# Silu of a scan's input and gate as (1 + tanh(x/2)) * x on two engines, with new estimated times in the planner

**Profile.** One profiled execution on the slowest core, in us unless ns is written; L12 is line 12 of the kernel. 1 busy time (PEld: TensorE's weight loads), 2 busy tenths in 40 slices (PEclk: granted clock), 3 DMA queues, 4 the chain that ended last, 5 costly groups with the idle time before them and its releaser, 6 DMA issues.

```text
span 3683.5 us, 45443 instructions
## 1 busy us (share of the span) xinstructions
PE 3313.8 (90%) x17537; PEld 2340.9 (64%) x17537; DVE 2111.8 (57%) x4050; ACT 1376.9 (37%) x2406; POOL 768.1 (21%) x633
## 2 busy tenths in 40 slices
PE   5768988899996998899999799889999979889998
PEld 4645554588874564468887455447887745447887
DVE  6555575647664666545765456564566455644554
ACT  1123534433332444443332344443333244453332
POOL 1013111123232220012233122001222213002331
PEclk8778888999998898889999789889999979889999
DMA  2011111012122210001111211101111122101221
GB/s 74 1 32 52 44 40 38 12 55 58 46 62 64 65 52 25 27 27 57 52 49 56 68 57 48 38 14 41 52 49 56 55 66 82 38 25 55 61 59 45
DMA packets 127433, 174.52 MB, mean 47 GB/s; under 512 B 20244, under 2 KB 90022, under 8 KB 127206
## 3 DMA queue, kind: packets, MB, share of 16 engines
q1 hardware_dynamic: 127218, 171.62, 16.0%
HBM read 147.42 MB, written 24.15 MB: 47 GB/s over the span
## 4 chain that ended last, share of the span: by engine, by line
PE 79%; DVE 9%; ACT 5%; issue 3%; DMA 1%; SPq 1%; POOL 0%; DVEq 0%; POOLq 0%; ACTq 0%
PE PS L1329 19%; PE PS L1343 19%; PE PS L983 9%; PE PS L1245 6%; PE PS L1223 4%; PE PS L1193 4%; DVE mx L1840 3%; ACT pt L1466 2%; PE PS L1104 2%; PE PS L1090 2%; PE PS L1066 2%; PE PS L1276 2%; PE PS L1257 1%; PE PS L1208 1%; PE PS L1094 1%
## 5 line engine op out<-in xcount | busy, mean ns | idle before, releaser
L1343 PE MATMUL PS<-mid,w 128*128 128x512 f32 x3072 | 782.1, 391 | 0.0
L1498 ACT ACTIVATE mid_in<-PS,eb 128x512 f32<-128x512 f32 x512 | 352.9, 690 | 992.9 <-PE PS L1329 992.8
L1343 PEld LDWEIGHTS PS<-mid,w 128*128 128x128 f32 x3072 | 579.8, 189 | 122.3
L1840 DVE TENSOR_REDUCE mx<-PS 128x2 f32<-128x308 f32 (+7 forms) x704 | 463.8, 702 | 275.9 <-PE PS L1197 168.7
L1466 ACT ACTIVATE pt<-PS 128x512 f32<-128x512 f32 (+4 forms) x1024 | 466.6, 524 | 396.2 <-PE PS L1223 240.1
L1987 DVE CAST mid<-mid_in 128x512 fp32r<-128x512 f32 x512 | 230.0, 449 | 572.2 <-ACT mid_in L1498 571.7
L1193 PE MATMUL PS<-keys,qs 96*128 96x154 bf16 (+4 forms) x1280 | 299.6, 332 | 130.3 <-issue 56.5
L1989 DVE TENSOR_TENSOR mid<-mid_in,mid 128x512 fp32r<-128x512 f32 x512 | 382.2, 746 | 17.6
L1223 PE MATMUL PS<-qs,keys 99*128 99x512 bf16 (+4 forms) x1024 | 317.2, 367 | 59.4 <-ACT pt L1466 33.8
L2116 POOL TENSOR_TENSOR w<-w_in,w 128x512 fp32r<-128x512 f32 x128 | 213.2, 1667 | 495.1 <-ACT w L1490 495.1
L1193 PEld LDWEIGHTS PS<-keys,qs 96*128 96x128 bf16 x1280 | 111.5, 109 | 280.1 <-issue 127.6
(11 more groups left out here) (250 smaller groups left out, 4907.5 us busy)
## 6 DMA issues: line engine op xcount, KB each, us to landing
w_in<-in_L_ffn_e_w SPq DMA_DIRECT2D x128, 256.0 KB, 2.8
w1a_in<-in_L_ffn_e_w SPq DMA_DIRECT2D x64, 256.0 KB, 2.6
w1b_in<-in_L_ffn_e_w SPq DMA_DIRECT2D x64, 256.0 KB, 3.0
keys<-k_store SPq DMA_DIRECT2D x48, 192.0 KB, 3.2
raw<-w_store SPq DMA_DIRECT2D x32, 256.0 KB, 3.7
oT<-w_store SPq DMA_DIRECT2D x32, 256.0 KB, 3.6
xq_store<-parts SPq DMA_DIRECT2D x16, 384.0 KB, 2.4
qs<-xq_store SPq DMA_DIRECT2D x32, 192.0 KB, 3.4
```

What stands on the lines that cost most here:

```text
L1343: m = nc.tensor.matmul(banks(use)[:, k * BANK:(k + 1) * BANK], w2[:, f, a, k * P:(k + 1) * P], mid[:, n % (LAG + 1), bb, :], start=(f == 0 ...
L1498: nc.scalar.activation(mid_in[:, n % (LAG + 1), BANK:], PS[:, 6 + n % 2, :], ACT.Gelu, bias=eb1[:, e, f:f + 1]).then_inc(gelu_made, 1)
L1840: nc.vector.tensor_reduce(mx[:, unit(b, s, n) % 2, t, j0:j0 + per], src, AX.X, ALU.max).then_inc(evicted["dve"], 1)
```

**Old kernel.**

- time, median of 3 runs: 3690.0 us (3689.73 to 3691.75)
- the profiled execution: 3684.77 us, span 3683.5 us
- mean granted TensorE clock: 0.915 of full speed
- PE busy: 3313.8 us (90%)
- DVE busy: 2111.8 us (57%)
- ACT busy: 1376.9 us (37%)
- POOL busy: 768.1 us (21%)
- the chain that ended last, by engine: PE 79%, DVE 9%, ACT 5%, issue 3%, DMA 1%

**Task.**

```python
xn = rmsnorm(x, norm_w)                      # x here is layernorm(x)
xz = xn @ in_proj_w
x_in, z = jnp.split(xz, 2, axis=-1)          # 512 channels each
x_in = jax.nn.silu(x_in)
a_mod = jax.nn.sigmoid(x_in @ A_proj_w + A_proj_b)
a_base = jax.nn.sigmoid(A_base)
B_in = x_in @ B_proj_w
C_in = x_in @ C_proj_w
y = liquid_scan(x_in, a_mod, a_base, B_in, C_in)   # h = a_t * a_base * h + b_t * x_t; y_t = sum_n h * c_t
y = (y + D * x_in) * jax.nn.silu(z)
return residual + y @ out_proj_w
```

**Change tried.** Silu(v) equals v/2 * (1 + tanh(v/2)). ScalarE now writes tanh(v/2) to the place where Silu's result went, and a new VectorE instruction adds 1 and multiplies by v from PSUM; that instruction, and no longer ScalarE's, counts as the eviction. The values so made are twice Silu; the factor is taken back by scales in instructions that are there already (`m_bc`, `m_A`, the end of `decay_far`, `m_fold`), and by one small multiplication of `Dw` at the start. `m_bc` becomes an Identity activation with a scale instead of a copy. The planner books 1.0 us of ScalarE and 1.25 us of VectorE for each of the two items in place of 2.4 us of ScalarE and a 1.3 us table (`TABLE`), so the order of all streams is laid out anew.

```diff
--- before.py
+++ after.py
@@ -59,7 +59,7 @@
          "m_U": 1.7, "m_J": 1.7, "m_y": 2.0, "m_out": 3.4, "x_turn": 1.7, "s_turn": 1.7, "r_turn": 1.7, "x_ctx": 0.5,
          "split": 1.7, "values": 1.3, "neg_rows": 0.5, "sums": 1.7, "spread": 0.6, "o_proj": 0.9, "logits": 1.6,
          "w_turn": 0.5, "e_bias": 1.7, "up": 1.35, "down": 1.35, "back": 1.7}
-OUT_US = {"m_turn": 0.9, "m_in": 2.4, "m_z": 2.4, "m_bc": 0.4, "m_A": 1.9, "m_rep": 2.5, "m_G": 0.6, "m_zT": 1.0,
+OUT_US = {"m_turn": 0.9, "m_in": 1.25, "m_z": 1.25, "m_bc": 0.4, "m_A": 1.9, "m_rep": 2.5, "m_G": 0.6, "m_zT": 1.0,
           "m_U": 1.8, "m_J": 1.0, "m_y": 0.85, "m_out": 0.7, "x_turn": 1.2, "s_turn": 1.6, "r_turn": 1.6, "x_ctx": 0.4,
           "split": 0.7, "values": 0.4, "neg_rows": 1.0, "sums": 0.3, "spread": 0.75, "o_proj": 0.75, "logits": 0.2, "w_turn": 0.7, "e_bias": 1.2, "back": 1.2}
 
@@ -195,13 +195,15 @@
             self.idle[bank] = use, done
         return done
 
-    def through(self, side, *item, after=0.0):
+    def through(self, side, *item, after=0.0, tanh=0.0):
 
 
         size = 2 if item[0] in PAIRS else 1
         yield 0.0, lambda: max(after, self.room(size))
         self.add(*item)
         self.fill(size, PE_US[item[0]], *item)
+        if tanh > 0.0:
+            self.uses[item].filled = self.clock.run("act", tanh, self.uses[item].filled)
         return self.evict(side, OUT_US[item[0]], *item)
 
 
@@ -214,8 +216,7 @@
         yield 1, done
         done = yield from self.through("act", "m_turn", b, q)
         yield 1, done
-        done = yield from self.through("act", "m_in", b, q)
-        self.clock.run("act", TABLE)
+        done = yield from self.through("dve", "m_in", b, q, tanh=1.0)
         yield 4, done
         yield from self.through("act", "m_bc", b, q)
         yield 2, 0.0
@@ -226,8 +227,7 @@
         for stage in range(4):
             done = self.work("dve", 2.7, "m_decay", b, q, stage, after=done)
             yield 2.5, done
-        done = yield from self.through("act", "m_z", b, q)
-        self.clock.run("act", TABLE)
+        done = yield from self.through("dve", "m_z", b, q, tanh=1.0)
         yield 2, done
         done = self.work("dve", 1.4, "m_fold", b, q, 0, after=done)
         yield 1.5, done
@@ -872,6 +872,7 @@
 
         x_in, out_stored = [sems("x_low_in", 2), sems("x_high_in", 2)], sems("out_stored", 2)
         m_eps, m_rsq, m_xs_made = sem("m_eps"), sem("m_rsq"), sem("m_xs_made")
+        x_tanh, z_tanh = sem("x_tanh"), sem("z_tanh")
         zx_made, p7_made, w_made, folded = sem("zx_made"), sem("p7_made"), sem("w_made"), sem("folded")
         scanned, j_made, yz_made = sem("scanned"), sem("j_made"), sem("yz_made")
 
@@ -1384,13 +1385,14 @@
                 if quarter(b, q) >= 2:
                     act.wait_ge(yz_made, group(b, q, 0) - KI // KP)
                 nc.scalar.activation(flat(xin2[:, q % 2]), banks(uses["m_in", b, q]),
-                                     ACT.Silu).then_inc(evicted["act"], 1)
+                                     ACT.Tanh, scale=0.5).then_inc(x_tanh, 1)
 
             def m_bc(b, q):
                 wait_full("m_bc", b, q)
                 if quarter(b, q) > 0:
                     wait_evicted(act, "m_rep", *divmod(quarter(b, q) - 1, NQ))
-                nc.scalar.copy(bcs, banks(uses["m_bc", b, q])[0:2 * N, 0:TQ]).then_inc(evicted["act"], 1)
+                nc.scalar.activation(bcs, banks(uses["m_bc", b, q])[0:2 * N, 0:TQ], ACT.Identity,
+                                     scale=0.5).then_inc(evicted["act"], 1)
 
             def m_A(b, q):
                 wait_full("m_A", b, q)
@@ -1398,13 +1400,13 @@
                 act.wait_ge(folded, quarter(b, q))
                 for c in range(KI):
                     m = nc.scalar.activation(th[:, c, :], banks(uses["m_A", b, q])[:, c * TQ:(c + 1) * TQ],
-                                             ACT.Tanh, bias=w_m["Ab_half"][:, c:c + 1], scale=0.5)
+                                             ACT.Tanh, bias=w_m["Ab_half"][:, c:c + 1], scale=0.25)
                 m.then_inc(evicted["act"], 1)
 
             def m_z(b, q):
                 wait_full("m_z", b, q)
                 act.wait_ge(zx_made, quarter(b, q) + 1)
-                nc.scalar.activation(flat(th[:]), banks(uses["m_z", b, q]), ACT.Silu).then_inc(evicted["act"], 1)
+                nc.scalar.activation(flat(th[:]), banks(uses["m_z", b, q]), ACT.Tanh, scale=0.5).then_inc(z_tanh, 1)
 
             def m_zT(b, q):
                 wait_full("m_zT", b, q)
@@ -1560,6 +1562,7 @@
                 nc.vector.tensor_copy(ident_bf[:], ident[:]).then_inc(const_made, 1)
                 nc.vector.tensor_copy(masks_bf[:], masks[:]).then_inc(const_made, 1)
                 dve.wait_ge(mamba_w, 16 * len(m_loads))
+                own.step(nc.vector.tensor_scalar(w_m["Dw"], w_m["Dw"], 0.25, None, ALU.mult))
                 dve.wait_ge(tabU_turned, 1)
                 chained(nc.vector.memset(flat(tabU[:]), 0.0))
                 for h in range(2):
@@ -1646,6 +1649,19 @@
                 nc.vector.tensor_tensor(by_place(CG, None), by_place(src[0:N, TQ:2 * TQ], None),
                                         by_place(gC[:], NC), ALU.mult).then_inc(evicted["dve"], 1)
 
+            def m_in(b, q):
+
+                x2 = flat(xin2[:, q % 2])
+                dve.wait_ge(x_tanh, quarter(b, q) + 1)
+                nc.vector.scalar_tensor_tensor(x2, x2, 1.0, banks(uses["m_in", b, q]), ALU.add,
+                                               ALU.mult).then_inc(evicted["dve"], 1)
+
+            def m_z(b, q):
+
+                dve.wait_ge(z_tanh, quarter(b, q) + 1)
+                nc.vector.scalar_tensor_tensor(flat(th[:]), flat(th[:]), 1.0, banks(uses["m_z", b, q]), ALU.add,
+                                               ALU.mult).then_inc(evicted["dve"], 1)
+
             def m_decay(b, q, stage):
                 Q, s = quarter(b, q), q % 2
                 a, F, Dv = chunks(th[:]), chunks(F2[:, s]), chunks(zx[:])
@@ -1697,7 +1713,8 @@
                 own.step(times(F[:, :, 3], F[:, :, 2], a[:, :, 3], ALU.mult))
                 wait_evicted(dve, "m_in", b, q)
                 own.settle()
-                nc.vector.tensor_tensor(flat(zx[:]), flat(zx[:]), flat(xin2[:, s]), ALU.mult).then_inc(zx_made, 1)
+                nc.vector.scalar_tensor_tensor(flat(zx[:]), flat(zx[:]), 0.5, flat(xin2[:, s]), ALU.mult,
+                                               ALU.mult).then_inc(zx_made, 1)
 
             def m_fold(b, q, stage):
                 s = q % 2
@@ -1705,7 +1722,8 @@
                 dve.wait_ge(zx_made, quarter(b, q) + 1)
                 own.settle()
                 if stage == 0:
-                    own.step(nc.vector.tensor_tensor(flat(F2[:, s]), flat(F2[:, s]), flat(th[:]), ALU.mult))
+                    own.step(nc.vector.scalar_tensor_tensor(flat(F2[:, s]), flat(F2[:, s]), 0.5, flat(th[:]),
+                                                            ALU.mult, ALU.mult))
                     return
                 for c in range(KI):
                     m = nc.vector.scalar_tensor_tensor(xin2[:, s, c, :], xin2[:, s, c, :], w_m["Dw"][:, c:c + 1],
@@ -2020,7 +2038,7 @@
                 dst = flat(X[:, b % 2, c * HT:(c + 1) * HT, :])
                 nc.vector.tensor_tensor(dst, dst, banks(uses["back", b, c]), ALU.add).then_inc(evicted["dve"], 1)
 
-            does = {"tables": tables, "tabU": tabU_, "m_stats": m_stats, "m_norm1": m_norm1, "m_norm2": m_norm2, "m_xs": m_xs_, "m_rep": m_rep,
+            does = {"tables": tables, "tabU": tabU_, "m_stats": m_stats, "m_norm1": m_norm1, "m_norm2": m_norm2, "m_xs": m_xs_, "m_in": m_in, "m_z": m_z, "m_rep": m_rep,
                     "m_decay": m_decay, "m_fold": m_fold, "m_G": m_G, "m_U": m_U, "m_scan": m_scan, "m_H": m_H, "m_y": m_y, "m_out": m_out,
                     "x_start": x_start, "x_norm": x_norm, "x_turn": x_turn,
                     "max": max_, "neg": neg_, "sums": sums, "spread": spread, "o_proj": o_proj,
```

**Predicted.** TensorE, busy 90% of the span, was taken as the bound, so only its waits in the attentions and the first scan could pay. Sum: 3690 - 17 + 6 = 3679 us, 8 times in 10 between 3652 and 3703.

**Effect.** Change in run time: +1.3%.

The changed kernel takes 3732.7 us (3730.6 to 3733.7) against 3689.9 us: a ratio of 1.0126, 95% interval 1.0097 to 1.0155, so it is slower, by 42.8 us between the medians and by about 46 us by that ratio. The mean granted TensorE clock is 0.911 (0.915 before).

A forecast was written before the change was run, and what follows sets the result against it.

The forecast's parts named there:

- the loads are worth 17 us: ScalarE: about 46 table loads go, 59 us, mostly off the path; half of TensorE's 33.8 us Exp waits saved, -17 us.
- VectorE's new step costs 6 us: 32 PSUM evictions, 39 us of VectorE; eight, 10 us, fall at the start, 6 us counted; small loss in the attentions.
- the 38.7 us that TensorE waits for the scan's states: At the start, VectorE is what TensorE waits for: 38.7 us for the scan's states.
- a bank pair is held for both steps: In the attentions: a pair of banks is held for two steps instead of one; loss should be small, no size given.
- the new order may move the time by 10 us either way: All engines' streams are laid out anew: some 10 us either way, direction unknown, not in the sum.
- The strongest way to the other side: Loads hidden all along, half of VectorE's 39 us reaches TensorE through banks freed later: 3710 us; slower in all 0.25.

**Why the prediction was wrong.**

The forecast was 3679 us, 0.3% faster; the kernel became 1.26% slower, 3733 us, outside the range. The main cause is the new VectorE step, which cost 66.5 us where 6 us were counted. This is shown by runs in the order of the kernel before, each with one thing more than the last (the kernel before took 3683 us beside them): taking the table loads away, with nothing new on VectorE, gave 3659 us, 23.5 us less than the kernel before; the new VectorE step in its place in the queue, with its waits but with 8 of its 1024 columns, brought that to 3695 us (+36 us); the whole step brought it to 3726 us (+31 us). The loads gave 23.5 us, and the new step took 66.5 us.

- **That the loads are worth 17 us, half of TensorE's 33.8 us of waits for the Exp: about right in size, but not by that way alone, so in part by luck.** They were worth 23.5 us (ratio 0.9938, interval 0.9916 to 0.9960), but that wait fell by 9.8 us and not by 17, and in the profiled executions TensorE's idle time fell by 3.6 us and its busy time by 15.5 us, at a higher granted clock (0.919 against 0.915).
- **That VectorE's new step costs 6 us, all of it at the start, and little in the attentions: the step that failed.** It was priced by its busy time alone, 32 x 1.22 = 39 us, cut down to what fell at the start. Of that busy time some 31 us reached the end (3695 us with 8 columns, 3726 us with all), though VectorE was busy for only 57% of the span. At the start the count held: in the profiled executions the work added 6.7 us to TensorE's idle time there. But it added 5.9, 6.6 and 6.6 us to batches 0, 1 and 2 as well, where the attentions run beside the next batch's scan and the forecast had next to nothing; in batch 3, with no scan beside it, the idle time stayed the same to 0.4 us. Of the 38.7 us that TensorE waits for the scan's states, which the forecast put at the start, 27.7 us lie there.
- **The wait in front of the step was not priced at all.** It costs 36 us by the medians, about as much as the work or more. VectorE goes through its items in order, and the new one stands ahead of instructions that were ready: VectorE was idle for 72 us and 45 us in front of the two multiplications. At the first scan of the changed kernel the operand was ready at 61.0 us and the scan began at 69.2 us, behind a multiplication for the next quarter whose product TensorE was still making. ScalarE had waited for the same product before, but there no scan stood behind it. In the profiled executions this wait alone made the start 17 us longer, with 10.5 us more of TensorE's idle time. The prediction said that a bank pair is held for both steps, and did not ask what stands behind the second one. The Trainium skill's page "TensorE: Matmul & The Clock Gate", in "Architectural detail: the array is 16× 32×32, not 1× 128×128", says that the queue of VectorE is strict first in, first out; this timeline agrees, with 8.2 us between the operand and the scan.
- **That the new order may move the time by 10 us either way: not what decided.** With the new arithmetic, the old order took 3726 us (1.0117) and the new one 3733 us (1.0126), which is no difference that these intervals can tell. The planner itself gave a warning that the prediction did not use: its own clocks, which run when the kernel is built, end at 3510 us for the kernel before and at 3550 us for the changed one. That these 40 us come near the 43 us measured may be chance, since the old order took about as long. Equal times in both orders do not make the order harmless: Silu on ScalarE, in the new order, took 3776 us (1.0250).
- **The strongest way to the other side**, hidden loads and half of VectorE's 39 us, 3710 us, had the side right and the reasons wrong: the loads were not hidden, and the step cost 66.5 us, more than all of its busy time.

The split between wait and work is that of the old order. In the new one, the changed kernel with 8 of 1024 columns took 3713 us (1.0090, 1.0067 to 1.0112, against 1.0126 with all): there the work is worth some 13 us, which these intervals (1.0097 to 1.0155 with all) do not tell from nothing, and the wait with the order the rest.

Part of each step comes with the granted clock. Its median was 0.916 in the kernel before, 0.921 with the loads gone, 0.917 with the wait and 0.915 with the work, and the executions of one kernel are shorter at a higher clock: timed together with the first two steps, those of the kernel before took 3686 us at 0.915, 3679 to 3680 us at 0.917 and 3673 us at 0.919. Compared at one clock, the loads gave 7 to 10 us (3676 us at 0.915, 3666 us at 0.919), the wait cost 22 to 26 us (3698 to 3701 us at 0.915, 3692 us at 0.919), and the work some 23 us (3717 us against 3693 to 3696 us at 0.917, on two chips on which the kernel before is alike). So the signs and the order of the steps hold at one clock, and the step still costs several times what the loads give; about 19 of its 66.5 us, and more than half of the loads' 23.5 us, go with another clock. TensorE's idle time in the profiled executions agrees: it fell by 3.6 us with the loads, and rose by 18.9 us with the wait and by 25.3 us with the work. Whether the steps moved the clock was not tested by itself.

What stays open is how the 36 us of the wait divide. The run with the wait alone has VectorE's queue held, and also banks and operands handed on later by a second engine. Holding the multiplications back until they were needed cut VectorE's idle time before them from 117 to 11 us, yet took 3794 us (1.0300 against the changed kernel's 1.0126); TensorE then stood 44 us for them instead of 10. An order laid out afresh for multiplications that come late was not tried.

**What to carry to other kernels.**

An operation that is moved to another engine can cost, beside its busy time, the time that the engine stands in front of it: look in the timeline for what will be behind it in the new queue, and for how long its operand is still being made. Look also for who waits for its result: the same work done as late as possible took 3794 us, worse than 3733 us. Here 39 us of work cost 66.5 us on the engine that carried the serial chain, and a gain of 23.5 us elsewhere could not pay for it. To price such a change, run it in steps with the order fixed: the saving alone, then the new instruction cut to a few columns, then the whole of it.

**What the runs showed of the hardware that was not expected.**

TensorE's busy time moves with the order, at the same matmuls. With Silu back on ScalarE but all items in the order of the changed kernel it was 3357.3 us, with a mean granted clock of 0.903, against 3313.8 us at 0.915 in the kernel before. In the stretch from the first raw output to the first mixture (columns: window, length, then busy time and count of PE, PEld, DVE, ACT and POOL, the granted clock, DMA share, GB/s), before and then that run:

```profile
246.60:710.30 463.70, 402.10 (x2435) 238.72 (x2435) 272.18 (x539) 200.89 (x376) 76.68 (x76) 0.88 0.13 38
```

```profile
255.40:754.20 498.80, 426.60 (x2454) 253.44 (x2453) 273.10 (x554) 202.19 (x378) 76.98 (x77) 0.84 0.12 35
```

Of the 35.1 us that this stretch became longer, 24.5 us are TensorE's busy time, for 19 more matmuls than 2435 and with the granted clock at 0.84 instead of 0.88 in the mean of the stretch, so between its two levels of 1.2 and 2.4 GHz it was at the lower one for longer; only 10.6 us are idle time. So here an order that fits its instructions badly cost more than the waits that the list of waits shows; that the waits lowered the clock was not tested by itself.
